# Three transposes per row in the last stage, the projection's bias inside its product, rotations of two tiles side by side, two buffers for normalised rows

## The edit

It has four parts. In the last stage a row is laid out as 352 columns, its last 32 columns three times, so that the third part is one transpose of 96 columns; VectorE and GpSimd write the two extra copies. The transpose of the next chunk's normalised rows also moves ahead on TensorE by two `c_down` blocks for the first tile and by two for the second. The projection's bias becomes two more rows of its product (a high and a low part, against ones), and GpSimd no longer adds the gated bias to `x`. In the first stage two tiles are rotated one behind the other at every second step, on the upper and the lower 64 rows of the array and into two banks; the third part of the product has one bank instead of two. Normalised rows have two buffers there, VectorE normalises a tile before it scales the heads of another, and the loops over tiles are unrolled on all engines.

```diff
             for c in range(CHUNKS):
                 body(c, 2 * c, c // half, (c + 1) // half if c + 1 < CHUNKS else None)
 
-        def batches(t):
-            return {d: (t + d) // TILES if t + d < NT else None for d in range(4)}
-
-        def tiles_of(eng, step):
-
-
-            for b in range(B):
-                step(TILES * b, 0, batches(TILES * b))
-                with eng.Fori(0, TILES // 2 - 2) as i:
-                    for j in (1, 0):
-                        step(TILES * b + 2 * i + (2 - j), j, batches(TILES * b + 1))
-                for t in range(TILES - 3, TILES):
-                    step(TILES * b + t, t % 2, batches(TILES * b + t))
+        def tiles_of(step):
+
+            for n in range(NT):
+                step(n, n % 2, {d: (n + d) // TILES if n + d < NT else None for d in range(6)})
 
...
+            sp.dma_start(w_proj_sb[BIAS.start:BIAS.start + 1, 2, :], b_proj.partition_broadcast(1)).then_inc(proj_loaded, 16)
...
+            sp.wait_ge(wproj_split, 3)
+            sp.dma_start(wp_h[BIAS.start + 1:BIAS.stop, 2, :], bias_low[BIAS.start:BIAS.start + 1, :]).then_inc(bias_moved, 16)
...
                 pool.wait_ge(gate_ready, 2 * r + b + 1)
-                pool.tensor_tensor(gate_bias[:, r, b, :], gate[:, r, b, :], bo_row[:, r, :], ALU.mult).then_inc(rows_ready, 1)
+                if r == 1:
+                    pool.tensor_tensor(gate_bias[:, b, :], gate[:, r, b, :], bo_row, ALU.mult).then_inc(rows_ready, 1)
...
                 wait(pool, oT2_psum, n - 1)
-                pool.tensor_copy(o_row[:, j, :].rearrange("p (g f) -> p g f", g=4),
+                rest = o_tok[:, 4 * b + 3:4 * b + 4, bass.ds(t, 1), GW - REM:GW].rearrange("p g t f -> p (g t) f")
+                pool.tensor_copy(thrice(o_row[:, j, :]), rest.broadcast_to([P128, PARTS - 1, REM])).then_inc(orow_ready, 1)
+                pool.tensor_copy(o_row[:, j, 0:H].rearrange("p (g f) -> p g f", g=4),
                                  o_tok[:, 4 * b:4 * b + 4, bass.ds(t, 1), :].rearrange("p g t f -> p g (t f)")).then_inc(orow_ready, 1)
-                wait(pool, x2_ready, n - 1)
-                pool.tensor_tensor(x_gb[:, j, :], x_sb[:, bass.ds(n, 1), :].rearrange("p t f -> p (t f)"),
-                                   gate_bias[:, 0, b, :], ALU.add).then_inc(xgb_ready, 1)
 
...
                 pool.wait_ge(oT2_ready, n + 1)
                 wait(pool, proj_ready, n - 1)
+                if n == 0:
+                    pool.wait_ge(orow_ready, 4)
+                    pool.memset(oT2_h[BIAS, :, 2, :], 1.0).then_inc(ones_set, 1)
+                    pool.wait_ge(ones_set, 2)
                 for rows, cs in ((P128, slice(0, 2)), (PARTS * REM, slice(2, 3))):
                     pool.tensor_copy(oT2_h[0:rows, j, cs, :], oT2[0:rows, j, cs, :]).then_inc(ocast_ready, 1)
...
+            for j in range(2):
+                c_inputs(2 + j, j, 0)
 
             def chunk_c(c_no, n0, b, b_next):
+                for j in range(2):
+                    c_out_residual(c_no, n0 + j, j, b)
                 if b_next is not None:
                     for j in range(2):
-                        c_inputs(n0 + 2 + j, j, b_next)
-                for j in range(2):
-                    c_out_residual(c_no, n0 + j, j, b)
-                    if b_next is not None:
                         c_low(n0 + 2 + j, j)
-                if b_next is not None:
+                    for j in range(2):
+                        if n0 + 4 + j < NT:
+                            c_inputs(n0 + 4 + j, j, (n0 + 4) // TILES)
                     for j in range(2):
                         c_rstd(n0 + 2 + j, j)
...
             def step_a(n, j, batch):
-                if batch[3] is not None:
-                    fill_z(n + 3, 1 - j)
+                if j == 0:
+                    for d in (4, 5):
+                        if batch[d] is not None:
+                            fill_z(n + d, d % 2)
                 act.wait_ge(qkv_psum, 3 * n + 2)
                 wait(act, ssq_ready, n)
-                act.activation(qk_sq, ps[:, 2 + 3 * j:4 + 3 * j, 0:H], ACT.Square).then_inc(sq_ready, 1)
+                act.activation(qk_sq, ps[:, Q_BANK[j]:Q_BANK[j] + 2, 0:H], ACT.Square).then_inc(sq_ready, 1)
                 if batch[2] is not None:
...
                 pe.wait_ge(zslot_ready, n + 1)
-                wait(pe, xrot_ready, n)
-                pe.matmul(ps[:, 0, 0:H], z_slot[halves(j), :], Y[halves(j), b, :], start=True, stop=True,
+                wait(pe, xrot_ready, n - 1)
+                pe.matmul(ps[:, ROT_BANK[j], 0:H], z_slot[halves(j), :], Y[halves(j), b, :], start=True, stop=True,
                           tile_position=(D * j, 0)).then_inc(rot_ready, 1)
 
             def turn(n):
+                xn = xn_c[:, n % 2, 0:H]
                 pe.wait_ge(xn_ready, n + 1)
                 wait(pe, xT_ready, n)
...
                 mm.then_inc(xT_psum, 1)
 
             def qkv(n, j, a):
-                to, cols = ps[:, 2 + 3 * j + a, 0:H], slice(H * a, H * a + H)
+                to, cols = ps[:, V_BANK if a == 2 else Q_BANK[j] + a, 0:H], slice(H * a, H * a + H)
                 for c in range(2):
                     for i, (xs, w) in enumerate(((xT_h, wqkv_high), (xT_h, wqkv_low), (xT_l, wqkv_high))):
...
-            rotate(0, 0, 0)
-            rotate(1, 1, 0)
+            for n in range(2):
+                rotate(n, n, 0)
             turn(0)
-            rotate(2, 0, 0)
+            for n in range(2, 4):
+                rotate(n, n % 2, 0)
             turn(1)
...
                 wait(pe, qkn_ready, 2 * n - 2)
-                wait(pe, v_kept, n - 1)
                 qkv(n, j, 0)
                 qkv(n, j, 1)
-                if batch[3] is not None:
-                    rotate(n + 3, 1 - j, batch[3])
+                if j == 1:
+                    for d in (3, 4):
+                        if batch[d] is not None:
+                            rotate(n + d, d % 2 ^ 1, batch[d])
                 if batch[2] is not None:
                     turn(n + 2)
...
 
-            tiles_of(pe, step_a)
+            tiles_of(step_a)
...
+            def turn_row(bank, row):
+                for c in range(2):
+                    pe.transpose(ps[:, bank, P128 * c:P128 * c + P128], row[:, P128 * c:P128 * c + P128], ident[:, :])
+                return pe.transpose(ps[0:PARTS * REM, bank, 2 * P128:3 * P128], row[:, 2 * P128:TRIPLE], ident[:, :])
+
             def c_turn_o(n, j, first=False):
                 banks = (C_FIRST_BANKS if first else C_BANKS)[j]
-                pe.wait_ge(orow_ready, n + 1)
+                pe.wait_ge(orow_ready, 2 * n + 2)
                 if not first:
                     wait(pe, oT2_ready, n)
-                for c in range(2):
-                    pe.transpose(ps[:, banks[0], P128 * c:P128 * c + P128], o_row[:, j, P128 * c:P128 * c + P128], ident[:, :])
-                for g in range(PARTS):
-                    mm = pe.matmul(ps[REM * g:REM * g + REM, banks[0], 2 * P128:3 * P128], o_row[:, j, 2 * P128:H], ident[:, :],
-                                   start=True, stop=True, tile_position=(0, REM * g))
-                mm.then_inc(oT2_psum, 1)
+                turn_row(banks[0], o_row[:, j, :]).then_inc(oT2_psum, 1)
...
-                pe.matmul(to, oT2_h[0:PARTS * REM, j, 2, :], wp_h[0:PARTS * REM, 2, :], start=False, stop=True).then_inc(proj_ready, 1)
+                pe.matmul(to, oT2_h[0:REM_ROWS, j, 2, :], wp_h[0:REM_ROWS, 2, :], start=False, stop=True).then_inc(proj_ready, 1)
...
-                c_down(c_no, 0, range(FF))
+                c_down(c_no, 0, range(7))
                 if b_next is not None:
                     c_turn_x(n0 + 2, 0)
-                c_down(c_no, 1, range(2))
+                c_down(c_no, 0, range(7, FF))
                 if b_next is not None:
                     c_turn_x(n0 + 3, 1)
-                c_down(c_no, 1, range(2, FF))
+                c_down(c_no, 1, range(FF))
...
                 if stats_of is not None:
                     dve.wait_ge(stats_ready, stats_of + 1)
                 wait(dve, xkept, n - 1)
-                dve.tensor_tensor(x_cur[:, j, :], ps[:, 0, 0:H], tile_of(n), ALU.add).then_inc(xrot_ready, 1)
+                dve.tensor_tensor(x_cur[:, j, :], ps[:, ROT_BANK[j], 0:H], tile_of(n), ALU.add).then_inc(xrot_ready, 1)
...
                 dve.bn_aggr(mean_var[:, j, :], stats[:, j, :]).then_inc(mv_ready, 1)
 
-            def normalise(n, j, stats_of=None):
+            def normalise(n, j):
                 dve.wait_ge(rstd_ready, n + 1)
-                wait(dve, xT_psum, n)
-                if stats_of is not None:
-                    dve.wait_ge(stats_ready, stats_of + 1)
-                dve.tensor_scalar(xn[:, :], x_cur[:, j, :], mean_var[:, j, 0:1], rstd[:, j:j + 1], ALU.subtract, ALU.mult).then_inc(xn_ready, 1)
+                wait(dve, xT_psum, n - 1)
```

(91 more changed lines are left out.)

## The computation

```python
x = x + einsum(z_rot - z, U)                 # z = x U, z_rot = z R; U from a QR of P, R = expm of a skew matrix
xn = ln(x) * (1 + sc_msa) + sh_msa           # the modulation comes from the condition vector
q, k, v = split(xn @ w_qkv + b_qkv)          # q and k are normalised per head
o = softmax(ln(q, g_q) @ ln(k, g_k).T * 18 ** -0.5) @ v
x = x + g_msa * (o @ w_proj + b_proj)
xn2 = ln(x) * (1 + sc_mlp) + sh_mlp
return x + g_mlp * (gelu(xn2 @ w1 + b1) @ w2 + b2)
```

## The kernel as it stood

| | before |
|---|---|
| time, median of 3 runs | 598.59 us (598.11 to 598.8) |
| the profiled execution: time, and span in the profile | 598.85 us, 597.1 us |
| busy in the span: PE, DVE, ACT, POOL | 557.8, 311.4, 391.0, 182.3 us |
| first stage, 152 to 177 us: PE, DVE, ACT, POOL busy | 24.98, 21.44, 18.77, 18.57 of 25.00 us |
| last stage, 464 to 590 us: PE, DVE, ACT, POOL busy | 126.00, 84.50, 74.46, 60.00 of 126.00 us |

### One profiled run, no edit

How to read it: one execution, slowest core, us unless ns; L and a number is a source line. 1 busy time by engine, 2 the same in 40 slices (tenths; PEclk the granted TensorE clock), 3 DMA queues, 4 the chain that set the end, 5 groups by cost and what they waited for, 6 DMA issues and landing times.

```text
span 597.1 us, 12469 instructions
## 1 busy us (share of the span) xinstructions
PE 557.8 (93%) x4532; PEld 295.6 (50%) x4532; DVE 311.4 (52%) x1068; ACT 391.0 (65%) x670; POOL 182.3 (31%) x353
## 2 busy tenths in 40 slices
PE   4999998779998899999999999999967999999997
PEld 3667777436666222222222222222125777777776
DVE  3788766347887913131313131317034677666673
ACT  0003110157776899999999999999916555665554
POOL 5534430137776700000000000010044546545530
PEclk9999999999999899999999999999977999999999
DMA  7919007400000000030000000300000000000000
GB/s 180 227 47 279 5 5 29 52 1 1 2 2 0 2 1 1 2 107 4 1 2 1 1 1 1 90 1 2 2 1 1 21 21 12 11 21 21 21 12 31
DMA packets 10772, 18.23 MB, mean 31 GB/s; under 512 B 2137, under 2 KB 8857, under 8 KB 10426
## 3 DMA queue, kind: packets, MB, share of 16 engines
q1 hardware_dynamic: 10714, 17.46, 13.3%
HBM read 14.44 MB, written 2.36 MB: 28 GB/s over the span
## 4 chain that ended last, share of the span: by engine, by line
PE 59%; ACT 22%; issue 12%; DVE 4%; POOL 1%; DMA 0%; ACTq 0%; SPq 0%; DVEq 0%; POOLq 0%
ACT arena L847 19%; PE ps L1301 9%; PE ps L1290 9%; PE ps L1175 4%; PE ps L1110 4%; PE ps L1161 4%; PE ps L932 3%; PE ps L918 3%; PE ps L960 2%; PE ps L934 2%; PE ps L1268 2%; PE ps L1093 2%; PE ps L1291 1%; PE ps L1040 1%; PE ps L945 1%
## 5 line engine op out<-in xcount | busy, mean ns | idle before, releaser
L847 ACT ACTIVATE arena<-ps 128x1024 f32<-128x1024 f32 x256 | 234.9, 1309 | 0.4 <-PE ps L1161 0.4
L1175 PE MATMUL ps<-arena,v_op 128*32 128x512 f32 x1024 | 137.0, 608 | 0.6 <-ACT arena L847 0.5
L1161 PE MATMUL ps<-arena 64*128 64x512 f16 x512 | 86.4, 387 | 6.7 <-DVE qkn L1488 0.7
L1161 PEld LDWEIGHTS ps<-arena 64*128 64x128 f16 x512 | 21.0, 93 | 101.2 <-ACT arena L847 94.2
L1565 DVE COPY o_acc<-ps 128x512 f32<-128x512 f32 x16 | 11.1, 692 | 99.8 <-PE ps L1175 99.8
L1290 PE MATMUL ps<-arena 128*128 128x256 f16 x432 | 59.0, 278 | 3.2 <-DVE arena L1701 3.2
L1301 PE MATMUL ps<-arena 128*128 128x288 f16 x288 | 56.7, 286 | 0.0
L630 POOL COPY v_op<-v_all 128x576 f32 (+1 forms) x8 | 5.4, 672 | 164.1 <-PE ps L1175 164.1
L889 ACT ACTIVATE arena<-ps,b_sb 128x256 f32<-128x256 f32 x72 | 33.6, 466 | 30.2 <-PE ps L1291 29.3
L1705 DVE TENSOR_TENSOR arena<-arena 128x256 f16<-128x256 f32 x72 | 33.5, 465 | 32.6 <-ACT arena L892 31.4
L1290 PEld LDWEIGHTS ps<-arena 128*128 128x128 f16 x432 | 41.0, 99 | 14.1 <-issue 6.6
(11 more groups left out here) (224 smaller groups left out, 1008.6 us busy)
## 6 DMA issues: line engine op xcount, KB each, us to landing
arena<-in_W_fold SPq DMA_DIRECT2D x1, 2304.0 KB, 17.6
x_sb<-in_x SPq DMA_DIRECT2D x2, 1152.0 KB, 15.2
out<-arena SPq DMA_DIRECT2D x16, 144.0 KB, 1.8
arena<-in_w_mod SPq DMA_DIRECT2D x1, 1944.0 KB, 11.2
qkn<-in_w SPq DMA_DIRECT2D x1, 1296.0 KB, 6.4
qkn<-in_x_t SPq DMA_DIRECT2D x1, 1152.0 KB, 7.5
v_all<-in_x_t SPq DMA_DIRECT2D x1, 1152.0 KB, 22.2
qkn<-in_w SPq DMA_DIRECT2D x1, 1152.0 KB, 5.6
```

Source lines behind the costliest of these rows:

```text
L847: act.activation(prob[:, u % 8, :], ps[:, slot:slot + 2, :].rearrange("p a q -> p (a q)"), ACT.Exp, scale=HD ** -0.5).then_inc(exp_done, 1)
L1161: mm = pe.matmul(ps[:, 2 * (n % SLOTS) + e, :], qk_op[rows, 1 - g % 2, 1, h, P128 * kt:P128 * kt + P128], qk_op[rows, 1 - g % 2, 0, h, 512 ...
L1175: mm = pe.matmul(ps[32 * h:32 * h + 32, PV, :], v_op[:, g % 2, kt, h, :], prob[:, (2 * w + h // 2) % 8, 512 * (h % 2):512 * (h % 2) + 512] ...
```

## On the chip

New time over old: 0.9767, so faster.

The changed kernel takes 584.58 us (median of 4 runs, 583.78 to 585.9) against 598.69 us (median of 4 runs, 598.11 to 598.98): a ratio of 0.9767, with a 95% interval from 0.9749 to 0.9786. The span of the profiled execution fell from 597.1 to 583.3 us, by 13.8 us.

| stretch | before, us | after, us | change |
|---|---|---|---|
| head, to the first product | 127.68 | 126.98 | -0.70 |
| first stage | 69.52 | 63.32 | -6.20 |
| attention | 237.10 | 237.10 | 0.00 |
| start of the last stage | 17.05 | 16.80 | -0.25 |
| last stage from the first `c_up` | 145.75 | 139.10 | -6.65 |

A forecast was written before the change was run, and what follows sets the result against it. TensorE was taken to bound both changed stages. From 598.6 us, 6.3 us came off for the last stage and 3.0 us for the first, giving 589.3 us, between 586.0 and 595.0 us.

The forecast's parts named there:

- The term for the first stage: First stage: two rotations on different array halves run together, 0.34 us saved per tile; nine tiles at 0.3 us plus vanished waits, 3 us.
- a few waits for ScalarE's fills: First stage: some waits for ScalarE's fills vanish, counted with nine tiles at 0.3 us in the 3 us.
- The last stage: Last stage: one transpose for three saves 0.24 us in 28 rows, 6.7 us; first two tiles 0.3; minus 0.7 waits: 6.3 us.
- The moved transposes: Last stage: moving the transposes ahead by six matmuls of 0.123 us each returns about 0.7 us to VectorE.
- The slower outcome: Last stage: copies make TensorE wait over 1.0 us in seven chunks; first stage gains nothing; 600.5 us; slower has chance 0.05.

## Review

### Why the prediction was wrong

The prediction was 589.3 us, between 586.0 and 595.0 us; the kernel took 584.58 us. The direction and the two places of the gain were right. The term for the first stage failed: 3.0 us forecast, 6.2 us measured.

**The main cause of the result** is two gains of nearly the same size. One is in the first stage, 6.2 us and 0.7 us ahead of it: rotations of two tiles run together on TensorE, which shortens its work, and VectorE's new order shortens a loop of waits that would have kept the old pace. The other is in the last stage, 6.9 us with its start, because one transpose replaces three small matmuls. With one rotation per step the first stage's pace lost 3.4 of its 6.2 us, with VectorE's old order 4.9 us; with the three small matmuls put back the chunks of the last stage lost 5.4 of their 6.5 us. Attention took 237.10 us in both traces.

**The first stage: the step that failed.** The prediction gave it 3.0 us: nine tiles at 0.3 us and a few waits for ScalarE's fills, because "VectorE, at 21.44 of 25 us, then binds nearly as tightly", above all in the second batch. The saving per tile was right (0.34 us, half of the rotation's 0.68 us), but nothing cut it off at nine tiles: the first twelve tile intervals gained 4.1 us from the pairs (49.04 us with one rotation per step, 44.95 us with two). VectorE did not bind. In two tiles of the changed kernel it was busy for 6.45 of 7.42 us and TensorE for all 7.42, and 44.95 us for twelve intervals are 7.49 us for two tiles, TensorE's 8.17 us of before less one rotation of 0.68 us. The second batch gained too, where the prediction gave it nothing: from the tenth tile's square to the last one's 24.15 us before and 22.62 us after.

What could have stopped the gain was a loop of waits, not VectorE's load, and the prediction had no term for it. In the old order VectorE normalises a tile at the end of its step, TensorE transposes it, ScalarE modulates it and only then takes the square root that VectorE scales the heads with, and behind this scaling VectorE normalises the next tile. With paired rotations and this order two tiles took 8.15 us: one step with both rotations, 4.16 us on TensorE alone, and one step without any, in which TensorE had less to do but the loop took 3.98 us. With one rotation in every step TensorE took 4.08 us per tile and hid the loop. So either change alone left the first twelve intervals at 49.0 us, and both together gave 44.95 us. From the first to the last tile the stage took 60.8 us with neither change, 60.7 us with pairs alone, 59.2 us with the order alone (its 1.6 us came in the last three tiles) and 55.8 us with both (62.0 us before). Pairs were worth 0.0 us without the order and 3.4 us with it. The prediction summed the pairs and gave the order nothing; that its 3.0 us erred on the low side and not on the high one is luck: with the pairs alone the stage would have gained 1.3 us.

The other 1.2 us of the stage, 62.0 to 60.8 us, came from the early fills, the second buffer and the unrolled loops together. The prediction had about 0.3 us for waits for the fills; TensorE's weight loads waited for them for 2.4 us in 8 places before and for 1.2 us in 5 places with neither of the two changes.

**The head** was not in the sum. The first two rotations shared a bank before, and the second waited until VectorE had read the first (118.20 and 120.23 us in the chain of waits); with two banks they start together, and the first product came 0.70 us earlier. That was read from the two traces; no run isolates it.

**The last stage: nearly the right total from two wrong sizes, which is luck.** The prediction took 0.24 us off a row and 0.7 us in all for waits, 6.3 us; 6.9 us came. A row saved more: besides the 0.24 us, three small matmuls lengthened the six matmuls behind them by 0.09 to 0.10 us (0.84 against 0.75 us). The section Tiling Modes of the Trainium skill's page "TensorEngine Tiling (Array Packing)" says that a change of tiling mode drains TensorE. The trace is in line with that, and adds the price. At 0.34 us a row, 28 rows are 9.5 us, and the chunks got 6.5 us. So about 3.0 us went into waits, where the prediction had 0.7 us: a chunk of 17.18 us has two waits of TensorE for VectorE, one at the transpose of the next chunk's first tile and one at the first matmul of the next chunk. At the weight loads they are up to 0.44 us each, 5.4 us in seven chunks.

**The moved transposes** were to return 0.7 us per chunk to VectorE. In the changed kernel they returned nothing. With the old place put back a chunk took 16.92 us instead of 17.18 us, and all chunks together 2.4 us less in the trace (by the measured ratios, 0.9733 against 0.9767 with overlapping intervals, 2.0 us). At the new place the transpose of the next chunk's first tile comes before VectorE's copies of that tile are ready, so TensorE waits, and the result of this chunk's first tile, which the blocks behind the transpose finish, comes 0.59 us later. With the old place VectorE waits 0.47 us for ScalarE's modulated tile, with the new one 0.51 us for that result, and its splits begin nearly as late, 5.01 and 5.06 us behind the chunk's first `c_down` matmul. The rest of the loss, 0.21 of 0.26 us, lies in the splits. GpSimd's addition of the gated bias is released by the late result and then runs beside a split of VectorE's (the low part of a tile's last columns), which takes 0.77 us instead of 0.28 us. That is read from the timelines of both kernels; no run isolates it.

**The slower outcome** that the prediction named had two halves, and both began to show. VectorE's copies, 0.31 us per tile as estimated, were to hold TensorE up by over 1.0 us in each chunk: the two waits above are 0.77 us per chunk at the weight loads, but a chunk was still 0.91 us shorter than the 18.09 us of before. And VectorE's order was to wait for GpSimd's reciprocal root: in the first stage it did, for 5.9 us in 13 places, and the root stood on the chain of waits, but the stage gained 6.2 us all the same. The 600.5 us given for this outcome are not worked out in the prediction: waits of 1.0 us in seven chunks would just use up the 7.0 us that its own figures save (6.7 and 0.3 us), and 600.5 us needs nearly 1.3 us in each.

What stays open: the 1.2 us of the first stage, whose three parts were not tried one by one, and about 1.1 us of the chunks, the difference between 135.3 us before and 134.2 us with the small matmuls put back. Most of the latter is a wait for VectorE before the first `c_up` matmuls of a chunk (six of them took 0.79 us before and 0.66 us with the small matmuls put back). Whether the moved transposes removed it or the bias inside the product, which takes an addition off GpSimd, was not tried.

### What to carry to other kernels

When the chain of waits runs through one engine alone, ask what the second-longest loop takes before sizing a saving there. Here a loop through three engines took 3.98 us under TensorE's 4.08 us: shortening TensorE's work alone gave 0.0 us, while shortening both gave 5.0 us. A busy share doesn't show such a loop; following one tile from engine to engine does. And a transpose that is put earlier only helps if its input is ready there: otherwise the wait moves to TensorE, and what stands behind it, on other engines too, comes later.

### What the runs showed of the hardware

Two tiles' rotations on the two halves of the array (64 rows each, into two banks) took 0.69 us together, one alone 0.68 us. Three matmuls of 32 columns against the identity took 0.35 us and cost 0.09 to 0.10 us more in the six matmuls behind them; one transpose of 96 columns took 0.11 us and cost nothing behind it. A subtraction of 32x128 elements on VectorE took 0.77 us in the seven chunks where an addition on GpSimd ran beside it, and 0.28 us where none did.
